# Eight flat steps of tile 0 given during the gathers, and the weights in fewer transfers

### Which function is being tuned?

```python
def reference(dense_ctx, ids, tbl_0, ..., tbl_31, W_top1, b_top1, W_top2, b_top2, W_top3, L0_rec_W):
    e = jnp.stack([tbl_0[ids[:, 0]], ..., tbl_31[ids[:, 31]]], axis=1)     # 2048 x 32 x 64
    idx_i, idx_j = np.triu_indices(32, k=1)                                # 496 pairs of fields
    left = jnp.einsum('bpd,pde->bpe', e[:, idx_i, :], L0_rec_W)            # a 64 x 64 matrix of each pair
    z = jnp.sum(left * e[:, idx_j, :], axis=-1)                            # 2048 x 496
    h = jnp.concatenate([z, dense_ctx], axis=1)                            # 2048 x 512
    h = jnp.maximum(h @ W_top1 + b_top1, 0.0)                              # 512
    h = jnp.maximum(h @ W_top2 + b_top2, 0.0)                              # 256
    return h @ W_top3                                                      # 2048 x 1
```

### What was edited?

Eight of the 30 flat steps, those of the first eight cells on tile 0, come first in the list of steps. TensorE gives them among the turns of the rows: one after arrivals 6, 9, 12 and so on to 27. VectorE multiplies them and sums them alone with one reduction over all 16 pairs. The other 54 steps follow after the last arrival. Which cells are tall and which flat is exchanged, so that the first flat cells need the fields that arrive first. W comes in three transfers of 10 cells and not 15 of 2, and seven small tensors come in one transfer, with GpSimd copying `dense` into `z`.

```diff
+def first_twin(s):
+    return 0 if s[0] == "own" else min(m for m, a, n in pieces(s))
...
+NEARLY = 8
+EARLY_AT = tuple(6 + n * 3 for n in range(8))
 CHUNK_CELLS = P // 16
-TALL_CELLS = ROW_CELLS[:N_TALL]
-FLAT_CELLS = ROW_CELLS[N_TALL:] + OTHER_CELLS + [("own",)]
+TALL_CELLS = ROW_CELLS[-N_TALL:]
+FLAT_CELLS = sorted(ROW_CELLS[:-N_TALL] + OTHER_CELLS, key=first_twin, reverse=True) + [("own",)]
...
+def arrived(c, t):
+    return 1 + ARRIVALS.index((t, first_twin(FLAT_CELLS[c])))
+EARLY = [("flat", c, 0) for c in range(NEARLY)]
...
-    flat = [("flat", c, t) for c in range(len(FLAT_CELLS)) for t in range(TB)]
+    flat = [s for s in (("flat", c, t) for c in range(len(FLAT_CELLS)) for t in range(TB)) if s not in EARLY]
     tall = [("tall", n) for n in range(NTALL)]
-    places = [n * (NSTEP - 4) // (NFLAT - 1) for n in range(NFLAT)]
-    return [flat.pop(0) if k in places else tall.pop(0) for k in range(NSTEP)]
+    places = [NEARLY + n * (NSTEP - NEARLY - 4) // (len(flat) - 1) for n in range(len(flat))]
+    return EARLY + [flat.pop(0) if k in places else tall.pop(0) for k in range(NEARLY, NSTEP)]
...
-SPARE_STEP = NLEFT
+SPARE_STEP = NEARLY + NLEFT
...
-    return k - NLEFT - 1 if k <= SPARE_STEP + NLEFT else k - NLEFT
+    return k - NLEFT - 1 if SPARE_STEP < k <= SPARE_STEP + NLEFT else k - NLEFT
...
+W_PIECES = [10] * 3
...
+REST = [("w_own", NM // 2 * D), ("w1", NCH * H1), ("w2", K1 * H2), ("w3", K2), ("b1", K1), ("b2", K2), ("dense", TB * ND)]
...
+LAST_FLAT = [max(AT["flat", i, t] for i in range(CHUNK_CELLS * c, min(CHUNK_CELLS * (c + 1), len(FLAT_CELLS)))
+                 for t in range(TB)) for c in range(FLAT_CHUNKS)]
+Z_FLAT_AT = {LAST_FLAT[c] + END_LAG + NLEFT + 1: c for c in range(FLAT_CHUNKS - 1)}
...
-            sp.dma_start(w_own[:, :, :], w_own_in).then_inc(w_own_loaded, 16)
-            sp.dma_start(z[:, :, FLAT_CHUNKS - 1, P - ND:P], dense_in).then_inc(dense_loaded, 16)
-            sp.dma_start(w1[:, :, :], w1_in).then_inc(top_loaded, 16)
-            sp.dma_start(w2[:, :, :], w2_in).then_inc(top_loaded, 16)
-            sp.dma_start(w3[:, :], w3_in).then_inc(top_loaded, 16)
-            sp.dma_start(b1[:, :], b1_in).then_inc(top_loaded, 16)
-            sp.dma_start(b2[:, :], b2_in).then_inc(top_loaded, 16)
+            sp.dma_start(rest[:, :], rest_in).then_inc(rest_loaded, 16)
...
+            pool.wait_ge(rest_loaded, 16)
+            pool.wait_ge(picks_ready, 1)
+            nc.gpsimd.tensor_copy(z[:, :, FLAT_CHUNKS - 1, P - ND:P], dense).then_inc(dense_ready, 1)
             for k in range(NSTEP):
-                if STEPS[k][0] == "flat":
-                    n = flat_before(k)
+                if STEPS[k][0] == "flat" and k >= NEARLY:
+                    n = flat_before(k) - NEARLY
...
                 if k + 1 in LENT:
                     copy_left(k + 1)
-                if STEPS[k][0] == "flat":
+                if STEPS[k][0] == "flat" and k >= NEARLY:
                     add_up(k)
...
-                dve.wait_ge(quartered, flat_before(k) + 1)
-                pairs = flat_products(k).rearrange("p (r d) -> p r d", d=D)[:, ACT_PAIRS:, 0:D // 4]
-                nc.vector.tensor_reduce(z[:, t, c, at + ACT_PAIRS:at + 16], pairs, AXIS.X, ALU.add).then_inc(summed_by_dve, 1)
+                pairs = flat_products(k).rearrange("p (r d) -> p r d", d=D)
+                if k < NEARLY:
+                    dve.wait_ge(prod_ready, k + 1)
+                    nc.vector.tensor_reduce(z[:, t, c, at:at + 16], pairs, AXIS.X, ALU.add).then_inc(summed_by_dve, 1)
+                else:
+                    dve.wait_ge(quartered, flat_before(k) - NEARLY + 1)
+                    nc.vector.tensor_reduce(z[:, t, c, at + ACT_PAIRS:at + 16], pairs[:, ACT_PAIRS:, 0:D // 4],
+                                            AXIS.X, ALU.add).then_inc(summed_by_dve, 1)
...
                     multiply_tall(k)
-                if k >= END_LAG and STEPS[k - END_LAG][0] == "flat":
+                if k < NEARLY:
+                    end_sums(k)
+                if k >= NEARLY + END_LAG and STEPS[k - END_LAG][0] == "flat":
                     end_sums(k - END_LAG)
...
-            for i, (t, m) in enumerate(ARRIVALS):
-                pe.wait_ge(rows_loaded[i], 32)
-                if i:
-                    pe.wait_ge(x_ready, i)
-                pair = rows[:, t, 2 * m:2 * m + 2, :].rearrange("p f d -> p (f d)")
-                nc.tensor.transpose(x_ps[:, i % K1, :], pair, ident[:, :]).then_inc(x_in_psum, 1)
-            pe.wait_ge(x_ready, len(ARRIVALS))
             pe.wait_ge(picks_ready, 1)
+            def turn_x(first, last):
+                for i in range(first, last):
+                    t, m = ARRIVALS[i]
+                    pe.wait_ge(rows_loaded[i], 32)
+                    if i:
+                        pe.wait_ge(x_ready, i)
+                    pair = rows[:, t, 2 * m:2 * m + 2, :].rearrange("p f d -> p (f d)")
+                    nc.tensor.transpose(x_ps[:, i % K1, :], pair, ident[:, :]).then_inc(x_in_psum, 1)
...
             for k in range(NSTEP):
-                if k < CAREFUL and k:
+                if k < NEARLY:
+                    turn_x(EARLY_AT[k - 1] if k else 0, EARLY_AT[k])
+                    pe.wait_ge(x_ready, arrived(*STEPS[k][1:]))
+                if k == NEARLY:
+                    turn_x(EARLY_AT[-1], len(ARRIVALS))
+                    pe.wait_ge(x_ready, len(ARRIVALS))
+                if 0 < k < NEARLY + CAREFUL:
                     pe.wait_ge(prod_ready, dve_before(k))
-                elif k > SPARE_STEP:
+                elif k >= NLEFT and k != SPARE_STEP:
                     if slot_user(k) in LENT:
```

More of the change, by code:

```diff
@@ L74 @@
 NSTEP = NTALL + NFLAT
+ARRIVALS = [(t, m) for t in range(TB) for m in range(NM - 1, -1, -1)]
+def arrived(c, t):
+    return 1 + ARRIVALS.index((t, first_twin(FLAT_CELLS[c])))
+EARLY = [("flat", c, 0) for c in range(NEARLY)]
+assert all(arrived(c, t) < at <= len(ARRIVALS) for (_, c, t), at in zip(EARLY, EARLY_AT))
 def step_list():
-    flat = [("flat", c, t) for c in range(len(FLAT_CELLS)) for t in range(TB)]
+    flat = [s for s in (("flat", c, t) for c in range(len(FLAT_CELLS)) for t in range(TB)) if s not in EARLY]
     tall = [("tall", n) for n in range(NTALL)]
-    places = [n * (NSTEP - 4) // (NFLAT - 1) for n in range(NFLAT)]
-    return [flat.pop(0) if k in places else tall.pop(0) for k in range(NSTEP)]
+    places = [NEARLY + n * (NSTEP - NEARLY - 4) // (len(flat) - 1) for n in range(len(flat))]
+    return EARLY + [flat.pop(0) if k in places else tall.pop(0) for k in range(NEARLY, NSTEP)]
 STEPS = step_list()
@@ L136, in slot_user @@
         return NSTEP - 3
-    return k - NLEFT - 1 if k <= SPARE_STEP + NLEFT else k - NLEFT
+    return k - NLEFT - 1 if SPARE_STEP < k <= SPARE_STEP + NLEFT else k - NLEFT
 assert LENT[-1] < NSTEP - 6
-ARRIVALS = [(t, m) for t in range(TB) for m in range(NM - 1, -1, -1)]
-W_PIECES = [2] * 15
+W_PIECES = [10] * 3
 W_BEGIN = [sum(W_PIECES[:c]) for c in range(len(W_PIECES) + 1)]
@@ L151, in w_piece @@
 def w_piece(i):
-    return i // 2
+    return sum(b <= i for b in W_BEGIN) - 1
+REST = [("w_own", NM // 2 * D), ("w1", NCH * H1), ("w2", K1 * H2), ("w3", K2), ("b1", K1), ("b2", K2), ("dense", TB * ND)]
+REST_BEGIN = {name: sum(n for _, n in REST[:i]) for i, (name, _) in enumerate(REST)}
+REST_SIZE = sum(n for _, n in REST)
 SUMS_AT = {AT["tall", NTALL // TALL_CHUNKS * (c + 1) - 1] + SUM_LAG: c for c in range(TALL_CHUNKS - 1)}
-Z_FLAT_AT = {AT["flat", CHUNK_CELLS * (c + 1) - 1, TB - 1] + END_LAG + NLEFT + 1: c for c in range(FLAT_CHUNKS - 1)}
+LAST_FLAT = [max(AT["flat", i, t] for i in range(CHUNK_CELLS * c, min(CHUNK_CELLS * (c + 1), len(FLAT_CELLS)))
+                 for t in range(TB)) for c in range(FLAT_CHUNKS)]
+Z_FLAT_AT = {LAST_FLAT[c] + END_LAG + NLEFT + 1: c for c in range(FLAT_CHUNKS - 1)}
 def build():
@@ L164, in build @@
     ids_in = dram("ids", (P, TB, F), I32)
-    dense_in = dram("dense", (P, TB, ND))
     w_in = dram("w_cross", (P, len(W_CELLS), BANK))
[L167 to L172, removed]
+    rest_in = dram("rest", (P, REST_SIZE))
     y_dram = nc.dram_tensor("y", (1, ROWS), F32, kind="ExternalOutput").ap()
@@ L185, in build @@
         w = sb("w", [P, len(W_CELLS), BANK])
-        w_own = sb("w_own_sb", [P, NM // 2, D])
+        rest = sb("rest_sb", [P, REST_SIZE])
         flat = sb("flat", [P, NFLATS, 2 * BANK])
@@ L191, in build @@
         zT = sb("zT", [P, NCH, TB, P])
[L192 to L196, removed]
         h1T = sb("h1T", [P, K1, ROWS])
@@ L199, in build @@
         y_sb = sb("y_sb", [1, ROWS])
+        part = lambda name: rest[:, REST_BEGIN[name]:REST_BEGIN[name] + dict(REST)[name]]
+        w_own = part("w_own").rearrange("p (j d) -> p j d", d=D)
+        w1 = part("w1").rearrange("p (c n) -> p c n", n=H1)
+        w2 = part("w2").rearrange("p (c n) -> p c n", n=H2)
+        w3, b1, b2 = part("w3"), part("b1"), part("b2")
```

(36 more changed lines are left out.)

### What did one profiled run look like?

How to read it: one execution, slowest core, us unless ns; L and a number is a source line. 1 busy time by engine, 2 the same in 40 slices (tenths; PEclk the granted TensorE clock), 3 DMA queues, 4 the chain that set the end, 5 groups by cost and what they waited for, 6 DMA issues and landing times.

```text
span 185.6 us, 3051 instructions; the slowest of 8 cores (180.1 to 185.6 us)
## 1 busy us (share of the span) xinstructions
PE 106.1 (57%) x856; PEld 66.8 (36%) x856; DVE 70.9 (38%) x88; ACT 78.4 (42%) x528; POOL 112.9 (61%) x140
## 2 busy tenths in 40 slices
PE   0001111031111111114646999999999999999995
PEld 0000000010000000001524555555676778887682
DVE  0000000000000000000209898999999798978011
ACT  0022111021111111010009998989898989854111
POOL 4777777777877777840207695959595958622000
PEclk9999999999999999999999999999999999999999
DMA  4999999931111111110000000000000000000000
GB/s 35 265 303 319 332 317 312 321 113 28 28 28 26 23 28 30 28 21 0 0 0 4 0 2 5 0 0 2 4 0 4 2 7 0 5 0 0 4 0 0
DMA packets 5506, 12.04 MB, mean 65 GB/s; under 512 B 2161, under 2 KB 2162, under 8 KB 5362
## 3 DMA queue, kind: packets, MB, share of 16 engines
q1 hardware_dynamic: 3442, 9.76, 16.8%
q0 software_dynamic: 2048, 2.10, 5.8%
HBM read 11.85 MB, written 0.00 MB: 64 GB/s over the span
## 4 chain that ended last, share of the span: by engine, by line
another core or an unknown queue 51%; PE 44%; DVE 2%; issue 1%; ACT 0%; DVEq 0%; ACTq 0%
PE left L475 15%; PE left L462 12%; PE side L489 9%; PE left L508 4%; PE left L455 2%; PE left L553 2%; DVE flat L395 1%; DVE tall L401 1%; PE left L557 0%; PE side L503 0%; ACT h2T L363 0%; PE left L559 0%; ACT y_sb L365 0%; DVEq L411 0%
## 5 line engine op out<-in xcount | busy, mean ns | idle before, releaser
L395 DVE TENSOR_TENSOR flat<-left,rows 128x1024 f32<-128x1024 f32 x30 | 36.5, 1217 | 100.3 <-remote 95.9
L297 POOL DMA_INDIRECT rows<-tbl,ids_sb x64 | 60.6, 946 | 18.6 <-issue 17.0
L330 ACT ACTIVATE flat<-flat 128x64 f32<-128x64 f32 x240 | 57.5, 245 | 5.1 <-DVE flat L395 5.1
L437 PE MATMUL side<-ident,rows 128*128 128x128 f32 x32 | 14.3, 447 | 69.2 <-DMA rows<-tbl,ids_sb 48.5
L330 ACT ACTIVATION_READ_ACCUMULATOR flat<-flat 128x1 f32 x240 | 45.7, 191 | 0.0
L475 PE MATMUL left<-x,w 64*128 64x256 f32 x248 | 34.5, 399 | 7.1 <-DVE flat L395 4.0
L306 POOL TENSOR_TENSOR flat<-flat 128x256 f32<-128x256 f32 x30 | 21.9, 730 | 23.8 <-DVE flat L395 23.7
L323 ACT ACTIVATE x<-side 128x128 f32<-128x128 f32 x32 | 8.9, 277 | 60.8 <-PE side L437 39.5
L437 PEld LDWEIGHTS side<-ident,rows 128*128 128x128 f32 x32 | 5.8, 182 | 77.4 <-issue 77.4
L462 PE MATMUL left<-w,x 64*128 64x512 f32 (+2 forms) x192 | 31.4, 438 | 0.8 <-ACT x L323 0.7
L475 PEld LDWEIGHTS left<-x,w 64*128 64x128 f32 x248 | 23.2, 191 | 20.3 <-issue 18.7
(11 more groups left out here) (31 smaller groups left out, 26.2 us busy)
## 6 DMA issues: line engine op xcount, KB each, us to landing
w<-w_cross SPq DMA_DIRECT2D x15, 512.0 KB, 6.8
rows<-tbl,ids_sb POOLq DMA_INDIRECT x64
w_sb<-w SPq DMA_DIRECT2D x1, 1024.0 KB
w_sb<-w SPq DMA_DIRECT2D x1, 512.0 KB
w_own_sb<-w_own SPq DMA_DIRECT2D x1, 256.0 KB
ids_sb<-ids SPq DMA_DIRECT2D x1, 32.0 KB, 1.8
z<-dense SPq DMA_DIRECT2D x1, 16.0 KB
w_sb<-w SPq DMA_DIRECT2D x1, 1.0 KB
```

What stands on the lines that cost most here:

```text
L297: pool.indirect_dma_start(rows[:, t, f, :], None, tables[f], bass.IndirectOffsetOnAxis(ap=ids[:, t, f:f + 1], axis=0),).then_inc(rows_load ...
L330: last = nc.scalar.activation(pair, pair, ACT.Copy, accum_out=z[:, t, c, at + r:at + r + 1])
L395: nc.vector.tensor_tensor(out, factors, right, ALU.mult).then_inc(prod_ready, 1)
L437: nc.tensor.transpose(x_ps[:, i % K1, :], pair, ident[:, :]).then_inc(x_in_psum, 1)
```

### How fast was the old version?

| What | us |
|---|---|
| median of 3 runs | 187.39 (187.09 to 188.10) |
| the profiled execution | 187.15 |
| span of its slowest core | 185.6 |
| spans of all cores | 180.1 to 185.6 |

### Faster or slower?

The kernel now needs 11.3% more time.

The changed kernel takes 209.20 us (median of 4 runs, 208.53 to 212.53) against 187.64 us before (median of 4 runs, 187.09 to 188.10). The ratio is 1.1135, with a 95% interval of 1.1095 to 1.1176: slower by about 11%.

What follows compares the result with a forecast made beforehand. The prediction took TensorE to bound the kernel from the last rows to the end. From 187.4 us it took 7.0 us for eight flat steps and 0.6 us more, giving 179.8 us, with a range of 176.2 to 183.8 us.

Steps and rivals of the forecast that it cites:

- eight early steps fit several times over between the arrivals of the rows: During the gathers: a flat step takes 2.08 us on TensorE and 1.23 us on VectorE, arrivals about 2.4 us apart.
- two waits on something unknown at the start of the main part: Main part's start: waits until 88.29 and 97.07 us on one core; the 14 us from 84.2 to 98.2 keep their shape.
- a gain there: Start of the main part: VectorE will have run by then, given 0 to 3 us; the sum takes 0.6 us.
- removing eight flat steps takes 7.0 us from TensorE's chain: Main part after the last arrival: eight flat steps fewer at 0.87 us each, 7.0 us saved on TensorE.
- VectorE's work or longer pieces of W might hold the gathers back: Gathers, strongest slower case: 0.15 us more for each of 64, ending 9.6 us later, about 189.5 us in all.
- counted nothing for the transfers: Loading: fewer transfers of W and constants in one end long before they are needed, so no gain or loss counted.

### Why was the prediction wrong?

The prediction was 179.8 us, with a range of 176.2 to 183.8 us; the changed kernel took 209.20 us. In what follows an early step is one of the eight flat steps given while GpSimd still gathers rows, and a turn is the transpose of a pair of fields on TensorE, which ScalarE copies.

**The main cause.** On one of the two dies TensorE becomes about five times slower in a stretch that the first early step sets off and that ends some 4 to 17 us after the last gather. An early step and the turn behind it take 14.4 us there, from one copy of ScalarE to the next, and 2.4 us on the other die; turns alone come every 2.8 to 2.9 us. The times are those of the engines that wait for TensorE; its own recorded durations stay as they were. On the slowest core the last turn's copy came at 120.7 us and not at 83.6 us. The kernel takes 209.2 us with the eight early steps and 191.3 us with the same transfers and none; with a single one it takes 197.9 us. With half of the gathers left out the slow stretch ended at 49 us in place of 92 to 99 us, and the six early steps behind it were on time. With all work put off by 35.2 us it ended at 130 us and the time rose by 35.7 us.

**The prediction said that eight early steps fit several times over between the arrivals of the rows.** This step failed, and with it the size and the sign of the forecast. It took 2.08 us for an early step, the recorded duration on TensorE, and arrivals 2.4 us apart. The duration holds on the second die only. On the first, an early step and the turn behind it took 14.4 us (copies at 64.82 and 79.23 us), the time of six arrivals.

**The prediction saw two waits on something unknown at the start of the main part, and let them stay or shrink.** This was the sign that was misread. Before the change VectorE's first product on the slowest core, core 3, started at 88.29 us, 1.96 us after the recorded end of its matmuls at 86.33 us; on core 5, of the other die, it started at 86.37 us, as soon as the matmuls ended at 86.26 us:

```profile
84.18 2.08 PE L462 MATMUL left<-w,x 64*128 64x512 f32 x4 [0.73 <-ACT x L323]
86.37 1.23 DVE L395 TENSOR_TENSOR flat<-left,rows 128x1024 f32<-128x1024 f32 x1 [86.37 <-PE left L462]
```

Cores 1 and 3 lost 4 to 5 us in this way (core 3 gave its sixth step at 98.24 us, core 5 at 93.57 us) between 84 and 97 us, and their die was 2.5 us slower (medians 184.1 and 181.6 us). The prediction took this as a fixed cost at the start of the main part, looked at its size on one core only, and moved matmuls in among the gathers, where it then lasted some 60 us. That it is the same slowness as after the change is argued from its signs (the same die, late signals, normal records) and not shown. For a gain there it named 0 to 3 us and took 0.6 us in the sum without a reason; no run shows such a gain by itself.

**The prediction said that removing eight flat steps takes 7.0 us from TensorE's chain.** This was right in the main where TensorE is undisturbed (it took 0.87 us a step, while flat steps of up to 1.13 us stand in the chain too): the four cores of the other die became 6.2 us faster on average (181.4 to 175.2 us), with the main part starting at 84.0 us on core 5, 84.2 us before.

**The prediction said that VectorE's work or longer pieces of W might hold the gathers back.** This was named as the strongest way to the slower side, at 189.5 us (its terms, 179.8 and 9.6 us, make 189.4). It didn't happen: a gather took 947 ns against 946 ns, and with W again in 15 transfers and all else as changed the kernel took 207.2 us. That the time might grow by something held back beside the gathers was right, but not what it was: it was TensorE, by about five times.

**The prediction counted nothing for the transfers.** This was a smaller miss. With the new transfers and order of cells but no early steps the kernel took 191.3 us, 1.0174 times the time before (1.0123 to 1.0225). On two cores of the slow die turns came late from 75 us on, and on the slowest core the first step's product 8.8 us after its first matmul, which looks like the same fault at another moment. Which of the transfers and the order of cells brings it forward wasn't tried.

**What it is not.** It isn't VectorE's work: with no early steps the turns were late before VectorE's first instruction. It isn't the values of W: with zeros for them in the early steps the time was 209.1 us. It isn't the length of W's transfers: with W in 15 of them it was 207.2 us. Nor is it a fixed delay of each signal from TensorE: a turn and a step each send one signal, and the turn took 2.5 us until its copy and the step 10.2 us until its product.

**Whether it is the clock stays open.** The record shows the full clock on both dies (1.00 on core 1 from 30 to 100 us). But the times don't settle it: the step took 5.0 times as long as on the other die (2.03 us), a turn 4.6 times (0.54 us), and one factor on all of TensorE's work would look much like that. The Trainium skill, TensorE: Matmul & The Clock Gate, Part 1, "Seeing it yourself", warns that the recorded clock has been unreliable and that the clock gate has been seen stuck at a quarter for over 50 us. The length resembles this case, where the stretch lasts some 60 us; no run here shows whether the recorded clock is right.

**What stays open.** What the gathers and TensorE share on that die, and whether the stretch ends because of the last gather or of something that follows it, since it ended 4 to 7 us after it with 32 gathers and 8 to 17 us after it with 64. Why the turns alone, one every 2.4 us, ran undisturbed until 84 us in the kernel before, while one step's matmuls at 32 us set the stretch off; and why one die has it and the other doesn't. Whether gathers by another path than GpSimd's would be free of it wasn't tried.

### What carries over to other kernels?

Before moving matmuls into a stretch in which TensorE looks idle, compare in each core's trace the recorded end of TensorE's instructions with the start of their consumers: a consumer that is idle and starts microseconds late (10.8 us here) is a sign that TensorE isn't free there, whatever its busy share says. Look at cores of both dies, since the slowest one sets the time and the cost may exist on one die alone. Where rows are gathered by GpSimd, try one moved step first: here one was enough to show it, 197.9 us against 191.3 us.

### What did the runs show of the hardware?

- TensorE can become some five times slower on all four cores of one die for some 60 us, while durations and clock in the record stay normal: turns alone came every 2.80 us (cores 4 and 6) or 2.91 us (cores 5 and 7) where ScalarE and TensorE alone would allow 0.97 us, and a step and the turn behind it took 14.4 to 14.6 us and not 2.4 us.
- Many of the delays of ScalarE on core 7 lie about 0.73 us apart (idle times of 1.91, 2.63 and 3.37 us, and of 13.55 and 14.28 us).
- The stretch ended 4 to 7 us after the last gather with 32 gathers (on core 7 at 49.3 us, after 42.8 us) and 8 to 17 us after it with 64; put off by 35.2 us with the gathers, it moved with them. Early steps given after the stretch, with no gathers beside them, were on time.
- On each of the three chips it hit one die, the same in every run on that chip, and the slow cores of the kernel before are on that die.
